# The sign product of a ternary quantizer, moved from GpSimd to VectorE

## What was changed

The product `q_tau` is issued on VectorE, between `q_mm` and `q_whb` of the same block. Before, VectorE's order was `q_mm` of block i, then `q_whb` of block i-1; now it is `q_mm`, `q_tau`, `q_whb` of block i, each of the last two behind a wait for the one before it. The semaphore counts follow, and ScalarE's sign waits for VectorE in place of GpSimd.

```diff
                 def v_m(i):
-                    return v_base + (1 if i == 0 else 2 * i)
+                    return v_base + 3 * i + 1
+
+                def v_tau(i):
+                    return v_base + 3 * i + 2
 
                 def v_wh(i):
-                    return v_base + (2 * i + 3 if i < 15 else 32)
+                    return v_base + 3 * i + 3
...
                             if sgf[2 * pk + 1] > 0:
-                                s.wait_ge(b.gE.h, sgf[2 * pk + 1])
+                                s.wait_ge(b.vE.h, sgf[2 * pk + 1])
...
-                    def emit_m(i):
+                    for i in range(16):
                         pp = i % 2
 
                         @blk.vector
...
                             v.wait_ge(b.tE.h, bcr)
                             v.tensor_tensor(mmv[:, pp, :], aTv[:, i, :],
-                                            ps_TH[pp][:, :], op=ALU.is_gt).then_inc(b.vE.h, 1)
...
+                                            ps_TH[pp][:, :],
+                                            op=ALU.is_gt).then_inc(b.vE.h, 1)
+                            v.wait_ge(b.vE.h, v_m(i))
+                            v.wait_ge(b.sE.h, s_sign(pS0, i // 2, pemb))
+                            v.tensor_mul(tauv[:, pp, :], mmv[:, pp, :],
+                                         sigv[:, i, :]).then_inc(b.vE.h, 1)
+                            v.wait_ge(b.vE.h, v_tau(i))
                             if i == 0 and whf > 0:
                                 v.wait_ge(b.ds("qwh").h, whf)
                             v.tensor_mul(prv.wh_out(i),
...
-                    emit_m(0)
-                    for i in range(1, 16):
-                        emit_m(i)
-                        emit_wh(i - 1)
-                    emit_wh(15)
...
-                if prv is not None:
-                    for i in range(16):
-                        @blk.gpsimd
...
-                            g.wait_ge(b.vE.h, v_m(i))
-                            g.wait_ge(b.sE.h, s_sign(pS0, i // 2, pemb))
-                            if i >= 2:
-                                g.wait_ge(b.vE.h, v_wh(i - 2))
-                            g.tensor_mul(tauv[:, pp, :], mmv[:, pp, :],
-                                         sigv[:, i, :]).then_inc(b.gE.h, 1)
```

More of the change, by code:

```diff
@@ L310, in emit_pipeline @@
                 emit_load(k + 1)
-                def g_tau(i):
-                    return G0 + i + 1
                 emb_k = (cur is not None) and (k + 1 < nsets)
@@ L466, in emit_pipeline, with _ @@
                     assert b.vE.n == v_base
-                    def emit_m(i):
+                    for i in range(16):
                         pp = i % 2
                         @blk.vector
-                        def _(v, i=i, pp=pp, pv=pv, aTv=aTv_[:, pv], bcr=bc_rec[i]):
+                        def _(v, i=i, pp=pp, pv=pv, pS0=prevS0, pemb=prev_emb,
+                              whf=whb_free, prv=prv, aTv=aTv_[:, pv],
+                              sigv=sigv_[:, pv], bcr=bc_rec[i]):
                             v.wait_ge(b.tE.h, bcr)
                             v.tensor_tensor(mmv[:, pp, :], aTv[:, i, :],
-                                            ps_TH[pp][:, :], op=ALU.is_gt).then_inc(b.vE.h, 1)
[L476 to L484, removed]
+                                            ps_TH[pp][:, :],
[5 more added lines that the diff above has]
+                            v.wait_ge(b.vE.h, v_tau(i))
                             if i == 0 and whf > 0:
@@ L490, in _ @@
                                          ).then_inc(b.vE.h, 1)
-                        b.vE.inc()
+                        b.vE.inc(3)
                         assert b.vE.n == v_wh(i)
-                    emit_m(0)
-                    for i in range(1, 16):
-                        emit_m(i)
-                        emit_wh(i - 1)
-                    emit_wh(15)
+                        sig_freeG[pv][i] = v_tau(i)
                     psS_carry = [v_wh(14), v_wh(15)]
@@ L501, in emit_pipeline @@
                     emit_vcasts(k + 1)
-                if prv is not None:
-                    for i in range(16):
-                        @blk.gpsimd
-                        def _(g, i=i, pp=i % 2, pv=pv, pS0=prevS0,
-                              pemb=prev_emb, sigv=sigv_[:, pv]):
-                            g.wait_ge(b.vE.h, v_m(i))
-                            g.wait_ge(b.sE.h, s_sign(pS0, i // 2, pemb))
-                            if i >= 2:
-                                g.wait_ge(b.vE.h, v_wh(i - 2))
-                            g.tensor_mul(tauv[:, pp, :], mmv[:, pp, :],
-                                         sigv[:, i, :]).then_inc(b.gE.h, 1)
-                        b.gE.inc()
-                        assert b.gE.n == g_tau(i)
-                        sig_freeG[pv][i] = g_tau(i)
                 elif cur is not None:
```

## What the kernel has to compute

```python
def ternary_quant(w_fp32, g=GROUP_SIZE):
    w = w_fp32.astype(jnp.bfloat16)
    w_g = w.reshape(-1, g)
    scale = jnp.clip(jnp.mean(jnp.abs(w_g), axis=-1, keepdims=True), 1e-08, None)
    q = jnp.clip(jnp.round(w_g / scale), -1, 1)
    w_hat = (q * scale).reshape(w.shape)
    return w + jax.lax.stop_gradient(w_hat - w)
...
x = x + 0.5 * _L0_ffn_ref(_layernorm(x, axis=-1), L0_ffn_w_gate_up, L0_ffn_w_proj)
x = x + _L0_attn_ref(_layernorm(x, axis=-1), L0_attn_wq, L0_attn_wk, L0_attn_wv, L0_attn_wo)
x = x + 0.5 * _L0_ffn_ref(_layernorm(x, axis=-1), L0_ffn_w_gate_up, L0_ffn_w_proj)
```

## Where the time went without the edit

| | before |
|---|---|
| time, median of 2 | 7585.85 us (7584.38 to 7587.33) |
| the profiled execution | 7586.02 us |
| its span on the slowest core | 7584.5 us |
| busy over the span: PE, DVE, ACT, POOL | 5833.7, 2551.9, 1523.1, 881.5 us |
| busy in 1000 to 2000 us: PE, DVE, ACT, POOL | 644.31, 517.03, 418.67, 382.10 us |
| granted TensorE clock in 1000 to 2000 us | 0.50 |
| `q_mm`, mean of one on DVE | 687 ns, 768 times |
| `q_whb`, mean of one on DVE | 680 ns, 768 times |
| `q_tau`, mean of one on POOL | 1150 ns, 768 times |

### Profiler output for the unedited kernel

The page is one execution under the profiler, slowest core; times in us unless marked ns, Lnnn a source line. Parts: engine busy times, 40 slices in busy tenths (PEclk is TensorE's granted clock), DMA queues, the critical chain, the costliest instruction groups (busy, mean ns, idle before and its releaser), DMA issues.

```text
span 7584.5 us, 70971 instructions; the slowest of 8 cores (7558.6 to 7584.5 us)
## 1 busy us (share of the span) xinstructions
PE 5833.7 (77%) x24410; PEld 2347.2 (31%) x24410; DVE 2551.9 (34%) x4134; ACT 1523.1 (20%) x1821; POOL 881.5 (12%) x772
## 2 busy tenths in 40 slices
PE   5666666666664999999999993455666769999999
PEld 1222222221221443444344442132111424444444
DVE  3555555555554112211221113334444221121121
ACT  4444444444440000000000000000565000000000
POOL 2333333333331000000000000000000000000000
PEclk6555555555556999999999996677666889999999
DMA  4333333333322334444443343233000433354334
GB/s 135 133 133 133 133 133 133 133 133 133 133 111 89 149 151 168 154 155 160 161 157 151 149 164 117 72 106 78 12 0 3 166 119 156 149 178 151 152 141 162
DMA packets 270667, 976.72 MB, mean 129 GB/s; under 512 B 111473, under 2 KB 119794, under 8 KB 170994
## 3 DMA queue, kind: packets, MB, share of 16 engines
q1 hardware_dynamic: 253330, 882.01, 32.4%
q10 hardware_dynamic: 16992, 90.19, 3.3%
HBM read 835.81 MB, written 136.31 MB: 128 GB/s over the span
## 4 chain that ended last, share of the span: by engine, by line
PE 70%; DVE 14%; issue 7%; DMA 6%; ACT 2%; POOL 1%; SPq 0%; DVEq 0%; POOLq 0%; ACTq 0%
PE f_pg L727 15%; PE f_pu L727 15%; PE f_py L931 14%; PE q_psS L382 5%; DVE q_whb L487 4%; PE q_psTH L384 4%; PE q_psT L350 4%; PE q_psG L367 3%; PE a_py L1638 2%; PE a_pq L1365 1%; DVE a_dsm L1550 1%; POOL q_tau L512 1%; PE a_pkv L1190 1%; DMA cache_wp<-q_whb 1%; DVE q_mm L474 1%
## 5 line engine op out<-in xcount | busy, mean ns | idle before, releaser
L727 PE MATMUL f_pg<-f_xn,f_wgu 128*128 128x512 bf16 x5120 | 1141.3, 381 | 84.0 <-DVE f_xn L190 51.3
L931 PE MATMUL f_py<-f_h,f_wp 128*128 128x512 bf16 x5120 | 1128.1, 383 | 32.2 <-DVE f_h L745 13.7
L727 PE MATMUL f_pu<-f_xn,f_wgu 128*128 128x512 bf16 x5120 | 1131.2, 379 | 0.0
L512 POOL TENSOR_TENSOR q_tau<-q_mm,q_sig 128x512 bf16<-128x512 bf16 x768 | 881.3, 1150 | 1469.0 <-DVE q_mm L474 1367.8
L382 PE MATMUL q_psS<-q_sg,sb_bsel 32*128 32x512 bf16 x768 | 452.4, 589 | 644.3 <-DVE q_whb L487 631.9
L474 DVE TENSOR_TENSOR q_mm<-q_aT,q_psTH 128x512 bf16<-128x512 bf16 x768 | 527.8, 687 | 1003.3 <-PE q_psTH L384 1003.3
L742 DVE CAST f_u<-f_pu 128x512 bf16<-128x512 f32 x320 | 219.9, 687 | 1855.4 <-PE f_pu L727 1855.4
L727 PEld LDWEIGHTS f_pg<-f_xn,f_wgu 128*128 128x128 bf16 x5120 | 502.8, 98 | 699.5 <-issue 102.0
L931 PEld LDWEIGHTS f_py<-f_h,f_wp 128*128 128x128 bf16 x5120 | 503.2, 99 | 661.2 <-issue 74.4
L727 PEld LDWEIGHTS f_pu<-f_xn,f_wgu 128*128 128x128 bf16 x5120 | 501.3, 98 | 603.8
L691 ACT ACTIVATE f_g<-f_pg 128x512 bf16<-128x512 f32 x320 | 173.7, 594 | 1966.6 <-PE f_pu L727 1966.5
(11 more groups left out here) (149 smaller groups left out, 3404.4 us busy)
## 6 DMA issues: line engine op xcount, KB each, us to landing
f_wgu<-cache_gu SPq DMA_DIRECT2D x320, 1024.0 KB, 6.8
q_nat<-wgu SPq DMA_DIRECT2D x32, 4096.0 KB, 17.9
f_wp<-cache_wp SPq DMA_DIRECT2D x90, 1024.0 KB, 8.5
f_wp<-cache_wp ACTq DMA_DIRECT2D x70, 1024.0 KB, 8.4
cache_gu<-q_whb SPq DMA_DIRECT2D x64, 1024.0 KB, 6.2
q_nat<-wp SPq DMA_DIRECT2D x16, 4096.0 KB, 15.8
cache_wp<-q_whb SPq DMA_DIRECT2D x64, 512.0 KB, 4.7
a_xnsb<-xn SPq DMA_DIRECT2D x44, 512.0 KB, 4.2
```

The lines of the kernel that those rows point to most:

```text
L512: g.tensor_mul(tauv[:, pp, :], mmv[:, pp, :], sigv[:, i, :]).then_inc(b.gE.h, 1)
L727: _li = t.matmul(ps[:, :], wguv[:, sl, gu, i, hs * 128:(hs + 1) * 128], xnv[:, i, :], start=(i == 0), stop=(i == NDC - 1))
L931: _li = t.matmul(ps_y[par][:, 0:TT], wpv[:, sl, j, :], hv[:, j, :], start=(j == 0), stop=(j == 63))
```

## On the chip

Run time went down by 5.4%.

The changed kernel takes 0.9456 of the time before, 95% interval 0.9442 to 0.947: it took 7168.23 to 7180.58 us, against 7583.71 to 7587.33 us before. In some executions, all three with the new order alone among them, the cores of one die or both show a lower granted clock and take longer, and no time given here is of such cores. The profiled execution took 7176.54 us, its slowest core 7175.0 us.

What follows compares the result with a forecast made beforehand. Blocks, bound before by a VectorE-TensorE ring, become VectorE-bound: 16 x 1.96 + 5.8 = 37.2 us a set, plus 0.4 allowed; 48 x (48.1 - 37.6) = 504 us saved, giving 7,082 us, range 6,990 to 7,180.

Steps and rivals of the forecast that it cites:

- the broadcast's round trip: Between VectorE's multiply and a later compare, via TensorE's broadcast: 1.26 us of idle VectorE per block, to hide behind three operations.
- the ring: Quantizing blocks before: compare needs TensorE's broadcast, which waits for the multiply before it; one turn 2.55 us, GpSimd's product beside it.
- The length of a new block: Quantizing block after the change: VectorE-bound, compare, product and multiply plus two waits, 1.96 us.
- the two waits: On VectorE in each new block: two waits for the operation just before, about 0.12 us each.
- Fits, tightly.: TensorE in a quantizing set: some 31 us of work at the lower clock fits the new set's time, tightly.
- the first scaling's wait for the store of the set before: At the start of a set: first multiplies wait for the previous set's store, allowed with 0.4 us.
- The stretch from the first cast to the first compare: Between block loops: two casts of 1.22 us, thresholds and first broadcast stay, about 5.8 us a set.
- The load: Load in a quantizing set: 17.2 us to landing, should just not stall block 12.
- The way to the other side: Quantizing blocks: if 1.26 us stay exposed, a block takes 3.22 us against 2.64, kernel 8,031 us; slower: chance 0.02.

## Afterwards

### Why the prediction was right, and where its size was off

**The main cause.** The kernel got faster because the broadcast's round trip between VectorE and TensorE no longer stands in every block: VectorE idled 1003.3 us ahead of the compares before and 90.0 us after. With the product moved to VectorE but the order of before kept, the kernel took 7549 us; with the new order but the product on GpSimd, about 7737 us; with both, 7177 us. With both and the broadcast held until the scaling just before was done, it took 8114 us; and with the round trip hidden by an earlier threshold broadcast and GpSimd kept, 6919 us. So the order hides the wait, and the faster product is what makes that order affordable: with the new order a block took 2.81 us with the product on GpSimd and takes 1.99 us with it on VectorE, and 0.72 us of these 0.82 are the product's length (1150 and 426 ns). The engine by itself is worth 35 to 50 us: 7549 us against 7586 us in the profiled executions, and against 7604 us, the median of the kernel before run beside it.

**What bounded the blocks.** The prediction named the ring from scaling over the broadcast to the next compare, and put GpSimd beside it. Right: taking GpSimd out of the unchanged ring brought 0.7%.

**The length of a new block.** Forecast: 0.69 + 0.12 + 0.42 + 0.12 + 0.61 = 1.96 us. Measured: 1.99 us. The product starts 0.85 us after its compare starts, and the scaling 0.53 us after the product. The first of the two waits cost 0.17 us and not the 0.12 us taken from another pair of operations; that is 0.5 us a set.

**"Fits, tightly."** This step failed. The prediction compared TensorE's sum of work, 31 us a set, with the time of a set (37.6 us), and priced the collision at nothing. But its work comes in a fixed order. The second broadcast of a pair waits for a scaling; two group sums and eight transposes follow it; only then comes the broadcast that the next compare but one needs. TensorE's timeline in the kernel after, around the late compare at 1013.29:

```profile
1009.28 0.58 PE L383 MATMUL q_psS<-q_sg,sb_bsel 32*128 32x512 bf16 x1 [0.98 <-DVE q_whb L487]
1009.66 0.63 PE L385 MATMUL q_psTH<-q_thb,sb_bsel 32*128 32x512 bf16 x1
1010.22 1.03 PE L368 MATMUL q_psG<-q_aT,sb_gsel 128*32 128x512 bf16 x2
1011.18 1.03 PE L351 MATMUL q_psT<-sb_idn,q_natb 128*128 128x128 bf16 x8
1012.15 0.60 PE L383 MATMUL q_psS<-q_sg,sb_bsel 32*128 32x512 bf16 x1
1012.55 0.63 PE L385 MATMUL q_psTH<-q_thb,sb_bsel 32*128 32x512 bf16 x1
```

TensorE waits 0.98 us at 1009.28, then works without a stop until the threshold lands at 1013.18. VectorE's scaling began at 1012.42 and took 0.69 us, so VectorE has been ready for 0.07 us then; the compare starts at 1013.29, and the block takes 2.26 us instead of 1.99. Over 46 sets this came 131 times, 122 of them at blocks 4, 8 and 12: 0.8 us a set. No run changed this order and nothing else, so it rests on the trace.

**The rest of the sum.** Averaged over 46 sets, a set took 39.6 us against 37.6 us forecast. Of these 2.0 us, 0.5 are the longer wait and 0.8 TensorE's order. Another 0.4 are a term that the prediction had and sized too small: the first scaling's wait for the store of the set before was allowed with 0.4 us and cost 0.8 us on the mean (43.8 us of idle VectorE in 45 sets, less the 0.11 us a set that stand there anyway). The stretch from the first cast to the first compare took 6.1 us, before as after, and not 5.8 us: 0.3 us. The last 0.1 us is 17 operations that started some 0.35 us late, for which the trace shows no cause. The time of a set before, 48.1 us, was read rightly. So 48 x (48.1 - 39.6), some 410 us, were saved and not 504: 94 us are missing, which is 48 times these 2.0 us within rounding. The 7,177 us lay 3 us below the upper end of the range of 6,990 to 7,180 us. The mechanism was right; that the time still fell inside the range was in part luck, as every term that was off was off to the same side.

**The load.** The prediction let a load of 17.2 us just not stall block 12 of a set. Right: in the set that starts at 998.80 us, the casts on ScalarE waited for the load until 1019.13 us, and the compare of block 12, at 1029.73 us, came 2.25 us after the one before it, just as late as those of blocks 4 and 8, which come before or beside that wait. Over 46 sets the compare was late at block 12 in 38, at block 4 in 44.

**The way to the other side.** It was to be 8,031 us if the round trip stayed in each block. With the changed kernel's broadcasts held until the scaling just before was done, it took 8114 us, and a block 3.34 us where 3.22 were forecast: 0.03 us for the longer wait and about 0.09 because the round trip then starts at the end of the scaling (0.69 us) and not 0.61 us after its start. The mechanism is real; the kernel avoids it as its two PSUM buffers for each broadcast let a broadcast wait for the scaling before the last.

**GpSimd and VectorE at one SBUF port.** The compare and the scaling show no relief from GpSimd's leaving: 687 and 680 ns before, 682 and 688 ns after. The few ns go with the order and not with GpSimd: with the product on VectorE in the order of before they are 687 and 681 ns, and with the product on GpSimd in the new order 681 and 688 ns. The Trainium skill, SBUF — State Buffer, section "Who interferes with whom", says that a VectorE instruction with at most one SBUF input, outside the 2-port modes, does not contend with GpSimd. By that rule nothing was to be won in these two, as each takes one input from PSUM, and the trace agrees.

### What to carry to other kernels

When two engines hand work back and forth, look for the wait that closes the ring, and ask what else would release it. Here VectorE's wait ahead of 768 compares fell from 1003.3 to 90.0 us when it finished a whole block before the next compare; issuing one of the two broadcasts earlier, under the wait that it really needs, brought more (6919 us against 7177 us) and kept the third engine's help. No run had both. A change that moves work and reorders it is two changes: each half alone gave 7549 and about 7737 us where both gave 7177 us. And once the ring is open, compare the order of the next engine's work with the need for it, not only its sum.

### What the runs showed of the hardware

A wait for the operation just before on VectorE has a price. Without such a wait, the next operation starts 0.60 us after a scaling of 0.69 us started, a little before it ends, and in the kernel before 0.61 us after a compare of 0.69 us; behind a wait for it, the product starts 0.85 us after a compare of 0.68 us. That is 0.25 us, for two operations back to back on one engine. The Trainium skill, VectorE: DVE Perf Modes, section "The DRAIN you can't avoid", tells of chained copies in which a semaphore after each cost nothing extra. These traces differ from that, and for these operations the measurement decides.

TensorE was granted the 1.2 GHz level in the stretch of the quantizing stage that is read here. The run with the early threshold broadcast, 200 to 1000 us (TensorE, weight load, VectorE, ScalarE, GpSimd busy, then clock, DMA share, GB/s):

```profile
200.00:1000.00 800.00, 715.70 (x2632) 250.88 (x2631) 574.27 (x891) 464.74 (x446) 432.97 (x377) 0.50 0.53 188
```

It was busy for 715.70 of 800 us there, with a granted clock of 0.50; in the kernel after it was 630.90 of the same 800 us, also with 0.50. The level was the same with both.
